# All bias additions of a graph-attention and expert kernel on VectorE instead of GpSimd

### Which function is being tuned?

```python
feats = v
for l in range(2):
    h = feats @ gnn_w[l] + gnn_b[l]
    h = einsum('bij,bjd->bid', adj, h) / deg      # adj = clip(attn + I, 0, 1)
    feats = gelu(h + feats)
out = attn @ v + (feats @ lin_w + lin_b)
x + layer_norm(out @ Wo) * gamma_out + (shared_ffn(x) + routed_ffn(x)) / 3
```

### Which lines change?

GpSimd's two functions for the bias additions go away. VectorE now calls its own in every batch, at the places that it had for them in the second and the last batch: the first half of `v + b1` in the fifth step of the pair loop, the second half ahead of the second half of layer 1, the first half of `f1 + b2` behind the norms of the values, the second half ahead of the second half of layer 2's scaling.

```diff
@@ GpSimd, batch(b)
-                def bias_v(hf):
-                    hs = slice(hf * PAIRS, (hf + 1) * PAIRS)
-                    need(pool, b, "vh_copied", 4 * hf + 4)
-                    if hf == 0:
-                        need(pool, b, "gelu2_done", 0)
-                    else:
-                        need(pool, b, "diag_set", PAIRS)
-                    pool.tensor_tensor(h1[:, :, hs, :], vh[:, :, hs, 0:DH],
-                                       b1_row[:].unsqueeze(1).unsqueeze(1).to_broadcast([P, T, PAIRS, DH]),
-                                       ALU.add).then_inc(sem["v_biased"], 1)
-                def bias_f1(hf):
-                    hs = slice(hf * PAIRS, (hf + 1) * PAIRS)
-                    need(pool, b, "gelu1_done", hf + 1)
-                    pool.tensor_tensor(h2[:, :, hs, :], f1[:, :, hs, :],
-                                       b2_row[:].unsqueeze(1).unsqueeze(1).to_broadcast([P, T, PAIRS, DH]),
-                                       ALU.add).then_inc(sem["f1_biased"], 1)
...
-                transfers = b.kind in ("second", "last")
-                if not transfers:
-                    bias_v(0)
                 weigh_values(0)
-                if not transfers:
-                    bias_v(1)
-                    bias_f1(0)
-                    bias_f1(1)
                 weigh_values(1)
@@ VectorE, batch(b)
-                    if transfers and s == 4:
+                    if s == 4:
                         bias_v(b, 0)
...
-                if transfers:
-                    bias_v(b, 1)
+                bias_v(b, 1)
                 norm_layers(b, 1, link)
                 scale_layer1(b, 1, link)
                 norm_values(b, 1, link)
-                if transfers:
-                    bias_f1(b, 0)
+                bias_f1(b, 0)
                 by(9)
                 bhidden(9)
                 scale_weigh2(b, 0)
...
                 by(11)
-                if transfers:
-                    bias_f1(b, 1)
+                bias_f1(b, 1)
                 scale_weigh2(b, 2)
```

More of the change, by code:

```diff
@@ L1263, in batch @@
                 second = b.kind == "second"
-                transfers = second or last
                 bhidden = lambda s: [block_hidden(b, n) for n in block_at(b.kind, 2, s)]
```

### Where does the old version spend its time?

How to read it: one execution, slowest core, us unless ns; L and a number is a source line. 1 busy time by engine, 2 the same in 40 slices (tenths; PEclk the granted TensorE clock), 3 DMA queues, 4 the chain that set the end, 5 groups by cost and what they waited for, 6 DMA issues and landing times.

```text
span 631.6 us, 13892 instructions
## 1 busy us (share of the span) xinstructions
PE 553.5 (88%) x4578; PEld 495.7 (78%) x4578; DVE 475.0 (75%) x1528; ACT 432.7 (69%) x1248; POOL 275.4 (44%) x195
## 2 busy tenths in 40 slices
PE   3798776797799999999999999999999999999744
PEld 3588666686688888898988989789897989888734
DVE  4689987776867867678677778687777777677984
ACT  4487744788368885887659885777758875689521
POOL 4723960077952335024621255024350246837840
PEclk9699999999899999999999999999999999999978
DMA  8400000011014213013040221203130130113200
GB/s 234 176 1 10 1 1 2 0 57 53 2 55 122 69 42 104 25 51 95 20 121 10 76 72 54 78 18 102 43 103 24 52 97 18 42 44 92 64 18 17
DMA packets 47541, 35.78 MB, mean 57 GB/s; under 512 B 5872, under 2 KB 45168, under 8 KB 47216
## 3 DMA queue, kind: packets, MB, share of 16 engines
q1 hardware_dynamic: 45136, 30.18, 16.5%
q0 software_dynamic: 2048, 4.20, 2.3%
q10 hardware_dynamic: 288, 0.52, 0.3%
HBM read 25.71 MB, written 9.18 MB: 55 GB/s over the span
## 4 chain that ended last, share of the span: by engine, by line
PE 40%; DVE 23%; issue 15%; ACT 13%; POOL 7%; DMA 0%; POOLq 0%; DVEq 0%; ACTq 0%
ACT work L765 5%; PE psum L1429 5%; PE psum L1431 4%; PE psum L1430 4%; POOL rows L637 4%; PE psum L1527 3%; PE psum L1542 3%; PE psum L1535 3%; PE psum L1460 3%; DVE work L996 3%; DVE negmax L999 3%; PE psum L1503 2%; PE psum L1466 2%; PE psum L1505 2%; PE psum L1504 2%
## 5 line engine op out<-in xcount | busy, mean ns | idle before, releaser
L765 ACT ACTIVATE work<-work,negmax 128x128 f32<-128x128 f32 (+1 forms) x256 | 114.1, 450 | 39.1 <-DVE negmax L999 38.9
L1019 DVE COPY_PREDICATED work<-ident,D 128x512 f32<-128x512 uint32 x64 | 54.4, 850 | 22.4 <-issue 22.2
L1503 PE MATMUL psum<-vh,et 128*128 128x130 f32 x256 | 51.9, 284 | 19.7 <-ACT vh L775 10.2
L694 POOL TENSOR_TENSOR vh<-vh,mx 128x1024 f32<-128x1024 f32 x16 | 40.1, 2507 | 53.2 <-DVE mx L1034 53.1
L1011 DVE TENSOR_TENSOR of_t_lo<-psum,of_t_hi 128x512 fp32r<-128x512 f32 x64 | 42.8, 689 | 27.0 <-ACT of_t_hi L839 26.8
L619 POOL TENSOR_TENSOR rstd<-var_eps,minus_half 128x2 f32<-128x2 f32 x7 | 5.0, 712 | 127.8 <-DVE var_eps L940 127.8
L1503 PEld LDWEIGHTS psum<-vh,et 128*128 128x128 f32 x256 | 38.8, 190 | 25.8 <-issue 15.6
L839 ACT CAST of_t_hi<-psum 128x512 fp32r<-128x512 f32 x64 | 36.0, 588 | 31.0 <-PE psum L1542 30.9
L770 ACT COPY et<-psum 128x384 f32<-128x384 f32 x128 | 56.0, 499 | 0.4 <-PE psum L1499 0.4
L996 DVE CUSTOM_DVE_ANT_0 work<-psum,mask 128x256 f32<-128x256 f32 x128 | 53.7, 419 | 0.0
L1499 PE MATMUL psum<-ident,work 128*128 128x128 f32 x384 | 52.6, 273 | 1.1 <-DVE work L1019 1.1
(11 more groups left out here) (235 smaller groups left out, 1872.7 us busy)
## 6 DMA issues: line engine op xcount, KB each, us to landing
blk<-in_L_ffn_We SPq DMA_DIRECT2D x117, 128.0 KB, 2.3
xb<-xs SPq DMA_DIRECT2D x39, 64.0 KB, 1.9
ys_rows<-yb SPq DMA_DIRECT2D x39, 64.0 KB, 1.6
xs<-f SPq DMA_DIRECT2D x2, 1024.0 KB, 7.0
x_in<-in_L_attn_x SPq DMA_DIRECT2D x8, 128.0 KB, 2.2
res<-yx SPq DMA_DIRECT2D x7, 128.0 KB
blk<-res SPq DMA_DIRECT2D x7, 128.0 KB
out<-blk SPq DMA_DIRECT2D x7, 128.0 KB, 1.9
```

Of the source, the lines that this page charges most:

```text
L765: nc.scalar.activation(e, e, ACT.Exp, bias=negmax[:, h, t:t + 1], scale=1.0, accum_out=D[:, h, t:t + 1]).then_inc(sem["exp_done"], 1)
L1019: V.copy_predicated(ex[:, r:r + 2, 0:3:2, :], ident[:].bitcast(U32).unsqueeze(1).unsqueeze(1).to_broadcast([P, 2, 2, P]), bc(D[:, 2 * p:2 ...
L1503: pe.matmul(dst[:, 0:VHW], et[:, i, 0:P], vh[:, 0, i, :], start=True, stop=True)
```

### How fast was the old version?

| what | before |
|---|---|
| time, median of 3 (lowest to highest) | 633.0 us (631.7 to 634.63) |
| the profiled execution | 633.3 us, span 631.6 us |
| PE busy | 553.5 us (88%) |
| VectorE (DVE) busy | 475.0 us (75%) |
| ScalarE (ACT) busy | 432.7 us (69%) |
| GpSimd (POOL) busy | 275.4 us (44%) |
| mean granted TensorE clock | 0.973 |

### What did the forecast say?

TensorE was taken to bound a mid batch, with at most 2.8 us to win. Terms 0.7 + 1.2 - 0.5 - 0.3 = 1.1 us a batch, 6.6 us for six on 633.0, gave 639.5 us, range 632 to 646 us.

### What happened to the run time?

The edit hardly moved the run time (-0.45%).

With all four bias additions on VectorE the kernel takes 630.23 us (median of 20 runs; 627.73 to 632.39). The ratio to the kernel before is 0.9955, 95% interval 0.9943 to 0.9967: slightly faster, by 2.8 us. The profiled executions have spans of 631.6 and 627.8 us.

The account below looks back on a forecast made before the run.

Parts of the forecast that it names:

- What bounds the kernel: Mid batch: TensorE bounds, busy 70.58 of 73.40 us at full clock; at most 2.8 us can be won.
- The stall that goes: VectorE's negation of 4 columns, 2.15 us behind GpSimd's bias addition: about 2.0 us of stall go in each of six batches.
- What the stall is worth: TensorE, busy 6.96 of the 7.00 us around the negation's stall, gets only 0.3 us back a batch.
- What the additions cost: Four additions on VectorE, 5.4 us a batch: first two meet some idle time; 0.7 + 1.2 - 0.5 us counted.
- the third addition: Ahead of the expert block whose activation follows 0.79 us idle; the rest, about 0.7 us, should reach TensorE.
- the fourth: Ahead of layer 2's last sum, where VectorE has no idle time to speak of: nearly all of it, 1.2 us, counts.
- slack: In the woven products: some 0.5 us a batch, taken off the fourth addition's cost.
- The other side: Stalls behind GpSimd delay the chain; 2.0 us a batch less some 1.2 gives 628 us; faster by over 0.5%: 0.10.
- The likelier case: Whole kernel slower, at 639.5 us; slower by over 0.5% had chance 0.66.

### Why was the prediction wrong?

**The main cause of the measured outcome.** The first half of `v + b1`, taken off GpSimd, is worth 1.93 us in a mid batch; the second half of `f1 + b2`, put on VectorE, gives 1.2 us of it back. Moved alone, the first addition brought the kernel from 633.09 to 623.24 us. With the other three moved and that one left it took 637.42 us. With all moved but the second half of `f1 + b2` it took 621.75 us. The change as made has both, and ends at 630.23 us against 633.0 us before it.

**What bounds the kernel: right as far as it went.** TensorE was said to bound the mid batches, with at most 2.8 us to win in one. The most that a run won is 1.95 us (71.41 us for a mid batch that had taken 73.36).

**The stall that goes: right in the mid batches.** A negation of four columns was said to lose about 2.0 us behind GpSimd's addition, in each of six batches. In a mid batch it took 2.15 us before and 0.17 us once that addition was on VectorE. In the first batch it took 1.86 us before and still 1.60 us with all four moved. The Trainium skill states the rule in "SBUF — State Buffer", section "Who interferes with whom": GpSimd and VectorE share one pair of ports, whoever starts first holds it for its whole instruction, and VectorE wants it in its two-port modes and, where GpSimd reads SBUF, for a second input in SBUF. By that rule, the trace agrees: the negation (2.15 us) and the diagonal copy (2.16 us) waited for GpSimd's end, while a product of `bhid` with PSUM, which reads SBUF once, took its usual 0.42 us in the middle of a weighing operation (it began at 362.92 us, the weighing ran from 361.56 to 363.48).

**What the stall is worth: the step that failed.** The prediction gave 0.3 us a batch, because TensorE was busy for 6.96 of the 7.00 us in which the stall lies. The run with that addition moved alone gave 1.93 us. A queue of work hides a stall only while it lasts. VectorE and ScalarE were late from there on, and TensorE stood still where it caught up with them: 0.29 us at 353.28 us, just beyond the stretch that was looked at, and 0.28 and 0.68 us some 17 to 19 us later. With the addition moved TensorE was 0.48 us ahead at the first of these. The other 1.46 us came through a second stall that was not counted at all. Half a microsecond earlier, VectorE's diagonal copy no longer fell just behind the start of a weighing operation, and took 0.93 us instead of 2.16 us; the negation behind it took 0.23 us instead of 0.72 us. In the kernel with all four moved and GpSimd's weighing delayed by 1.10 us, that copy fell behind a start again and took 1.96 us, the mid batch lost 0.98 us, and the kernel took 634.75 us. So 0.98 of the 1.46 us is shown by putting the stall back; the other 0.48 us agrees with the copy and the negation, which stayed that much shorter together than before the change.

These two windows, the mid batch before and the same batch with the first addition moved alone, also show how far a busy figure may be taken (columns: window, its length, busy time and instructions of PE, PEld, DVE, ACT and POOL, granted clock, DMA share, GB/s):

```profile
346.00:419.36 73.36, 70.54 (x604) 63.84 (x603) 54.41 (x177) 54.29 (x161) 24.53 (x13) 1.00 0.22 62
```

```profile
342.12:413.55 71.43, 69.89 (x604) 63.69 (x603) 51.86 (x178) 54.33 (x161) 22.44 (x12) 1.00 0.22 64
```

The same 604 matmul instructions count 70.54 us and 69.89 us as busy, at the full granted clock in both: 0.65 us of the 1.93 us won had been counted as work of TensorE, and 1.28 us as idle. The Trainium skill, "Perfetto Trace Analysis", section "Identifying the Most-Contended Engine", warns that the matmul busy share is no good measure of how close TensorE is to its limit, since matmuls are pipelined. By that rule, the trace agrees: the busy time of the same instructions moved by 0.65 us, so 6.96 of 7.00 us busy was not a proof that nothing could be won.

**What the additions cost: the sum close, its terms not.** The prediction had 0.7 us for the third addition and 1.2 us for the fourth, less 0.5 us of slack: 1.4 us a batch. With three additions moved and the first left on GpSimd, a mid batch grew by 1.18 us. That the sum came within 0.3 us is luck, as two errors nearly cancelled. The third addition cost nothing: TensorE lost no time until the first product with Wo, and with only the fourth put back on GpSimd no part of the gain was lost. The fourth cost 1.20 us, where 0.7 us had been left for it after the slack: it took 1.80 us and not 1.22, and the sum had no wait for it behind GpSimd. The 1.46 us that the prediction read as the price of such an addition was itself a mean of three of 1.21 us and one of 2.20 us.

**The other side.** The prediction had named it, with 628 us: the stalls behind GpSimd are what delays the chain, 2.0 us a batch less 1.2 us for the fourth addition. That is the mechanism found, but its terms agree in part by luck. The 2.0 us were those of the negation alone, which brought TensorE 0.48 us; the rest of the 1.93 us came from the diagonal copy. The gain of 0.45% falls among the outcomes within 0.5%, which had been given 0.24; faster than that had 0.10, and slower 0.66. The likelier case, slower at 639.5 us, came from the 0.3 us above: with 1.93 us in their place, the prediction's other terms give -0.5 us a batch, and the trace has -0.74 us.

**The first batch, and what stays open.** The first batch does not follow the mid batches. Counted from GpSimd's operation at 48 us, which lies ahead of all additions, it takes 56.59 us before the change, 56.52 us with all four additions moved, 54.96 us with all but the fourth and 55.12 us with all but the first. There it is the fourth addition that falls just behind the start of a weighing operation, if all four are moved:

```profile
88.31 2.20 POOL L679 TENSOR_TENSOR l<-l,vh 128x1024 f32<-128x1024 f32 x1
...
88.60 2.99 DVE L1031 TENSOR_TENSOR h<-f,b_row 128x1024 f32<-128x1024 f32 x1
```

It took 2.99 us, and 1.23 us in the run that left the first addition on GpSimd. So moving the first addition too, when the other three had been moved, gained in the mid batches and cost 1.40 us in this one, in the one profiled execution of each. Moved alone it gained 0.66 us there (55.93 us). What the other three additions are worth there one by one no run shows.

### What carries over to other kernels?

- Two engines that share a path stall each other by when they meet, not by how much they do. Price a move of work by the stalls it removes and by those it shifts into or out of step, and follow the lateness until the bounding engine catches up with it, not only through the stretch where the stall lies.
- Test each part of a bundled move alone. Here one quarter of it was worth 9.9 us over the kernel, and another quarter gave back most of that.
- An operation much longer than its equals (2.15 us for a negation of four columns, beside 0.17 us) can be a wait inside a busy figure; look for what the neighbour was doing.

### What did the hardware show that was not expected?

- VectorE's wait behind GpSimd is recorded inside the operation and counts as busy: 2.15 us for a negation of 0.17 us. VectorE took on 33.8 us of additions, its other operations took 23.8 us less, and its busy time grew by only 6.5 us.
- GpSimd and VectorE took turns at the ends of operations. A copy that arrived 0.29 us ahead of the start of GpSimd's next operation took 0.93 us and drew out that next one from 1.92 to 2.39 us; one that arrived 0.36 us behind such a start took 2.16 us.
- A delay of 1.10 us on GpSimd, 19 us ahead of the first use of its result, cost 0.98 us in every mid batch.
